# Four looked-up couples in place of three, with the schedule of folds and sums moved to suit, in an eight-core recommender kernel

**Profile.** One profiled execution on the slowest core, in us unless ns is written; L12 is line 12 of the kernel. 1 busy time (PEld: TensorE's weight loads), 2 busy tenths in 40 slices (PEclk: granted clock), 3 DMA queues, 4 the chain that ended last, 5 costly groups with the idle time before them and its releaser, 6 DMA issues.

```text
span 79.9 us, 1427 instructions; the slowest of 8 cores (75.9 to 79.9 us)
## 1 busy us (share of the span) xinstructions
PE 63.8 (80%) x352; PEld 33.3 (42%) x352; DVE 58.0 (73%) x86; ACT 53.5 (67%) x406; POOL 58.0 (73%) x83
## 2 busy tenths in 40 slices
PE   2992898989894938978289999688977999966881
PEld 2230794966742312332134333132222675551860
DVE  3059992006439899999467999999999999993310
ACT  6400101021297999999979599999999849997311
POOL 3587888878887730399999999999989998960000
PEclk9999999999999999999975899999999999999999
DMA  0497979769997978778687759549100000000000
GB/s 8 57 344 117 307 143 371 169 216 241 224 231 193 279 223 259 163 252 211 258 243 206 238 103 324 180 79 400 81 4 0 0 0 0 0 8 0 0 0 0
DMA packets 4444, 12.25 MB, mean 153 GB/s; under 512 B 1074, under 2 KB 1075, under 8 KB 4436
## 3 DMA queue, kind: packets, MB, share of 16 engines
q1 hardware_dynamic: 3604, 11.31, 47.7%
q0 software_dynamic: 832, 0.85, 6.0%
HBM read 12.16 MB, written 0.00 MB: 152 GB/s over the span
## 4 chain that ended last, share of the span: by engine, by line
POOL 33%; PE 23%; ACT 19%; issue 11%; DMA 7%; DVE 5%; ACTq 0%
POOL prod L281 18%; ACT prod L471 14%; POOL rows L273 13%; PE front_ps L333 7%; DMA rows<-tbl_dram,idx 4%; PE unit_ps L379 4%; DVE prod L516 4%; PE front_ps L395 3%; PE unit_ps L355 3%; PE unit_ps L439 2%; DMA idx<-ids_dram 2%; DVE z L531 1%; ACT field_t L460 1%; PE unit_ps L429 1%; ACT field_t L455 1%
## 5 line engine op out<-in xcount | busy, mean ns | idle before, releaser
L516 DVE TENSOR_TENSOR prod<-unit_ps,rows 128x896 f32<-128x896 f32 (+5 forms) x36 | 37.2, 1044 | 11.6 <-PE unit_ps L379 7.7
L471 ACT ACTIVATE prod<-prod 128x64 f32<-128x64 f32 x188 | 45.1, 245 | 0.0
L379 PE MATMUL unit_ps<-k_sb,field_t 64*128 64x448 f32 (+5 forms) x144 | 35.0, 587 | 7.6 <-ACT field_t L460 4.2
L471 ACT ACTIVATION_READ_ACCUMULATOR prod<-prod 128x1 f32 x188 | 35.8, 190 | 0.0
L273 POOL DMA_INDIRECT rows<-tbl_dram,idx x26 | 24.9, 959 | 7.0 <-POOL idle L300 4.1
L281 POOL TENSOR_TENSOR prod<-prod 128x320 f32<-128x320 f32 (+3 forms) x27 | 21.5, 807 | 4.9 <-DVE prod L516 4.5
L379 PEld LDWEIGHTS unit_ps<-k_sb,field_t 64*128 64x128 f32 x144 | 12.5, 197 | 22.1 <-issue 8.5
L531 DVE TENSOR_REDUCE z<-prod 128x8 f32<-128x256 f32 (+10 forms) x37 | 15.8, 442 | 0.0
L333 PE MATMUL front_ps<-ones,look_table 128*64 128x128 f32 x96 | 9.2, 373 | 0.0
L333 PEld LDWEIGHTS front_ps<-ones,look_table 128*64 128x64 f32 x96 | 8.3, 198 | 0.6 <-issue 0.4
L538 DVE TENSOR_TENSOR ones<-unit_ps,numbers 128x1024 f32<-128x1024 f32 x6 | 6.9, 1218 | 2.2 <-PE unit_ps L322 2.2
(11 more groups left out here) (34 smaller groups left out, 27.7 us busy)
## 6 DMA issues: line engine op xcount, KB each, us to landing
k_sb<-kmat_dram SPq DMA_DIRECT2D x14, 512.0 KB
look_table<-tbl_dram SPq DMA_DIRECT2D x3, 512.0 KB
w_sb<-w_dram SPq DMA_DIRECT2D x2, 512.0 KB
k_sb<-kmat_dram SPq DMA_DIRECT2D x3, 256.0 KB
w_pack<-w_dram SPq DMA_DIRECT2D x1, 516.0 KB, 5.3
rows<-tbl_dram,idx POOLq DMA_INDIRECT x26, 4.5
idx<-ids_dram SPq DMA_DIRECT2D x1, 20.0 KB, 1.8
look_idx<-look_ids_dram SPq DMA_DIRECT2D x1, 3.0 KB
```

Of the source, the lines that this page charges most:

```text
L379: last = nc.tensor.matmul(unit_ps[:, u % UNIT_SLOTS, n, 0:(r1 - r0) * EMBED], field_t[half, k, :], k_sb[half, cols], start=True, stop=True)
L471: last = nc.scalar.activation(terms, terms, ACT.Copy, accum_out=z[:, col:col + 1])
L516: nc.vector.tensor_tensor(prod[:, u % PROD_SLOTS, :, 0:r1 - r0, :].rearrange("p h r j -> p h (r j)"), unit_ps[:, u % UNIT_SLOTS, :, 0:n], ...
```

**Timings so far.**

| | before |
|---|---|
| time, median of 3 runs | 82.8 us (82.11 to 82.93) |
| the profiled execution: its time, its span | 81.72 us, 79.9 us |
| spans of the 8 cores | 75.9 to 79.9 us |
| TensorE, VectorE, ScalarE, GpSimd busy | 63.8, 58.0, 53.5, 58.0 us |
| gathers on GpSimd | 26, 24.9 us |
| folds on GpSimd, first and second | 27, 21.5 us; 9, 4.6 us |
| one-hot comparisons on VectorE | 6, 6.9 us |
| look-up matmuls on TensorE | 96, 9.2 us |
| bytes moved by DMA | 12.25 MB |

**Reference program.**

```python
e = jnp.stack([tbl_f[ids[:, f]] for f in range(32)], axis=1)      # (1024, 32, 64) f32
ROW, COL = np.triu_indices(32, k=1)                               # 496 pairs
p, q = e[:, ROW], e[:, COL]
kp = jnp.einsum('bpj,ipj->bpi', p, kernel)                        # kernel (64, 496, 64)
z = jnp.sum(kp * q, axis=-1)                                      # (1024, 496)
h = jnp.concatenate([z, dense_ctx], axis=1)                       # (1024, 512)
h = jnp.maximum(h @ W_top1 + b_top1, 0.0)                         # 512 x 512
h = jnp.maximum(h @ W_top2 + b_top2, 0.0)                         # 512 x 256
y = h @ W_top3                                                    # (1024, 1)
```

**Modification.** Couple 7 is looked up from whole tables too (the order of the fields is changed so that couple 7 has small tables), which leaves 24 gathers; the ids are spread over the partitions in three parts and other PSUM slots; the last two one-hot comparisons stand behind the product of unit 0; one zero matmul is added behind the spread ids; the first look-up comes ahead of the first transpose; folds go between the gathers from the 15th on in place of the 16th, beginning with unit 7 in place of unit 9, which makes folded units 7 to 35 (9 to 35 before); the units folded twice are every second one of units 16 to 35 (ten) in place of units 27 to 35 (nine); `prod` has 12 slots in place of 14; ScalarE's share of blocks, and how many units later it and VectorE sum a unit, are changed.

```diff
 
 
-ORDER = [0, 1, 2, 4, 3, 5, 7, 9, 6, 8, 11, 18, 10, 12, 13, 14, 15, 16, 17, 19] + list(range(20, 32))
+ORDER = [0, 1, 2, 4, 3, 5, 7, 9, 6, 8, 11, 18, 10, 12, 20, 22, 13, 14, 15, 16, 17, 19, 21] + list(range(23, 32))
 assert sorted(ORDER) == list(range(FIELDS))
-LOOKED = [1, 3, 5]
+LOOKED = [1, 3, 5, 7]
 LOOK_BLOCKS = 8
+
+ID_PARTS = [slice(0, 2 * 128), slice(2 * 128, 6 * 128), slice(6 * 128, 8 * 128)]
 LOOK_ROWS = LOOK_BLOCKS * P
 
...
 UNITS.insert(len(UNITS) + 1 - _n, (INNER, 0, BANK_BLOCKS))
 NUNITS = len(UNITS)
 FIRST_UNIT = [0] + [min(u for u, unit in enumerate(UNITS) if unit[0] == k) for k in range(1, PAIRS)] + [NUNITS]
-PROD_SLOTS = 14
+PROD_SLOTS = 12
 
 Z_OF = [2 * sum(r1 - r0 for _, r0, r1 in UNITS[:u]) for u in range(NUNITS + 1)]
...
 
 GATHERED = [f for f in range(FIELDS) if f // 2 not in LOOKED]
-FOLDS_FROM = 16
+FOLDS_FROM = 15
 IDLE = 3 * P
 
...
 
 EARLY, LAST = 1, 1
-BETWEEN = list(range(9, 9 + len(GATHERED) - FOLDS_FROM))
+BETWEEN = list(range(7, 7 + len(GATHERED) - FOLDS_FROM))
 BEHIND = list(range(BETWEEN[-1] + 1, NUNITS - LAST))
-TWICE = BEHIND[len(BEHIND) // 2:]
+TWICE = BEHIND[::2]
 FOLDED = BETWEEN + BEHIND
 ACT_SUMS_AFTER = {}
 for _u in range(NUNITS):
-    ACT_SUMS_AFTER.setdefault(min(_u + (2 if _u < 12 else 3), NUNITS - 1), []).append(_u)
+    ACT_SUMS_AFTER.setdefault(min(_u + (2 if _u < 8 else 4), NUNITS - 1), []).append(_u)
 ACT_BLOCKS, _owed = [], 0.0
 for _u, (_k, _r0, _r1) in enumerate(UNITS):
-    _share = (0 if _u < EARLY else 0.60 if _u < FIRST_UNIT[5] else 0.45 if _u < FIRST_UNIT[8] else 0.37 if _u < BEHIND[0]
+    _share = (0 if _u < EARLY else 0.70 if _u < FIRST_UNIT[5] else 0.55 if _u < FIRST_UNIT[8] else 0.37 if _u < BEHIND[0]
               else 0.34 if _u < NUNITS - LAST else 0.28)
     _owed += _share * (_r1 - _r0)
     ACT_BLOCKS.append(min(int(_owed + 0.5), _r1 - _r0 - 1))
     _owed -= ACT_BLOCKS[-1]
-FOLD_LAG = {u: 5 if u < BEHIND[0] else 6 if u < NUNITS - 8 else 5 if u < NUNITS - 6 else 4 if u < NUNITS - 4 else 3 for u in FOLDED}
+FOLD_LAG = {u: 4 if u < BEHIND[0] else 6 if u < NUNITS - 8 else 5 if u < NUNITS - 6 else 4 if u < NUNITS - 4 else 3 for u in FOLDED}
 DVE_SUMS_AFTER = {}
 for _u in range(NUNITS):
     DVE_SUMS_AFTER.setdefault(min(_u + FOLD_LAG.get(_u, 1), NUNITS - 1), []).append(_u)
...
 IN_FRONT = {u: [] for u in range(NUNITS)}
 for _k in range(1, PAIRS):
     if _k == 1:
-        IN_FRONT[0] += [("pair", 0), ("look", 1)]
+        IN_FRONT[0] += [("look", 1), ("pair", 0)]
     if _k in LOOKED:
 
         IN_FRONT[FIRST_UNIT[_k] + 1].append(("back", _k))
...
         turn_bank = turn_ps[:, 0:P]
 
-        ids_ps = [unit_ps[:, UNIT_SLOTS - 1, 0, 0:2 * P], unit_ps[:, UNIT_SLOTS - 1, 1, 0:(2 * len(LOOKED) - 2) * P]]
+        ids_ps = [unit_ps[:, 1, 0, 0:2 * P], unit_ps[:, 2, 0, 0:4 * P], unit_ps[:, 2, 1, 0:2 * P]]
         look_ps = front_ps[:, 0, :]
 
         def dve_blocks(u, half=EMBED):
...
 
             def spread_ids():
                 pe.wait_ge(ones_row_set, 1)
-                for n, cols in enumerate([slice(0, 2 * P), slice(2 * P, 2 * len(LOOKED) * P)]):
+                for n, cols in enumerate(ID_PARTS):
                     pe.wait_ge(look_row_set, n + 1)
                     nc.tensor.matmul(ids_ps[n], ones_row[:, :], look_row[:, cols],
                                      start=True, stop=True).then_inc(ids_spread, 1)
...
                     else:
                         pe.wait_ge(kept, TURNS.index(("pair", k)) + 1)
                     wait_pieces(("k", k_piece(K_AT[k + 1] - 1)))
-                if u == UNIT_SLOTS - 1:
+                if u == 1:
+                    pe.wait_ge(ones_found, 2)
+                if u == 2:
                     pe.wait_ge(ones_found, 2 * len(LOOKED))
                 if u >= UNIT_SLOTS:
                     pe.wait_ge(prod_done, u - UNIT_SLOTS + 1)
...
             pe.wait_ge(zeros_set, 1)
             warm(WARM_BEGIN)
             spread_ids()
+
+            nc.tensor.matmul(unit_ps[:, 0, 0, 0:2 * P], zeros[:, 0:P], zeros[:, 0:2 * P], start=True, stop=True)
             pe.wait_ge(ident_set, 1)
             for u in range(NUNITS):
                 for kind, n in IN_FRONT[u]:
...
                 last.then_inc(act_summed, 1)
 
             act.wait_ge(look_ids_loaded, 16)
-            for cols in [slice(0, 2 * P), slice(2 * P, 2 * len(LOOKED) * P)]:
+            for cols in ID_PARTS:
                 nc.scalar.copy(look_row[:, cols], look_idx[:, cols]).then_inc(look_row_set, 1)
             for u in range(NUNITS):
                 for turn in IN_FRONT[u]:
...
             def find_ones(n):
 
                 shape = [P, LOOK_BLOCKS, P]
-                dve.wait_ge(ids_spread, 1 if n < 2 else 2)
-                of_field = ids_ps[0][:, n * P:(n + 1) * P] if n < 2 else ids_ps[1][:, (n - 2) * P:(n - 1) * P]
+                part = max(i for i, cols in enumerate(ID_PARTS) if cols.start <= n * P)
+                dve.wait_ge(ids_spread, part + 1)
+                of_field = ids_ps[part][:, n * P - ID_PARTS[part].start:(n + 1) * P - ID_PARTS[part].start]
                 nc.vector.tensor_tensor(ones[:, n, :, :], of_field.unsqueeze(1).to_broadcast(shape),
                                         numbers[:, :].unsqueeze(2).to_broadcast(shape),
                                         ALU.is_equal).then_inc(ones_found, 1)
...
             dve.wait_ge(ids_loaded, 16)
             nc.vector.tensor_copy(numbers[:, :], idx[:, FIELDS:]).then_inc(numbers_set, 1)
             dve.wait_ge(numbers_set, 1)
-            for n in range(2 * len(LOOKED)):
+            for n in range(6):
                 find_ones(n)
             for u in range(NUNITS):
                 multiply(u)
+                if u == 0:
+                    find_ones(6)
+                    find_ones(7)
                 for n in DVE_SUMS_AFTER.get(u, []):
                     sum_unit(n)
             dve.wait_ge(w2_loaded, 16)
```

**Estimate beforehand.** Table and look-up waits bound the front to about 20 us; from about 30 us VectorE and ScalarE were nearly full, with GpSimd the chain to 59.7. Gains of 1.0 and 0.3 us: 82.8 - 1.3 = 81.5 us, range 79.9 to 83.3.

**Outcome.** The edit cost 3.7% of the run time.

| | before | after |
|---|---|---|
| time, median | 82.68 us (82.11 to 82.93, 4 runs) | 84.46 us (83.90 to 84.79, 4 runs) |
| ratio to before | 1 | 1.037 (95%: 1.022 to 1.053) |
| profiled execution: time, span | 81.72, 79.9 us | 84.38, 82.6 us |
| spans of the 8 cores | 75.9 to 79.9 us | 79.1 to 82.6 us |
| TensorE, VectorE, ScalarE, GpSimd busy | 63.8, 58.0, 53.5, 58.0 us | 71.7, 59.3, 55.9, 56.9 us |

The kernel became slower by 3.7%. The ratio is larger than that of the two medians (1.022) because it compares undisturbed runs alone, and the medians hold others too.

The account below looks back on a forecast made before the run.

Parts of the forecast that it names:

- The fourth look-up costs TensorE 1.97 us between 20 and 30 us, where it was idle for 2.9 us: TensorE, 20 to 30 us: the added look-up's 1.97 us was to hide mostly in 2.9 us of idle time.
- the strongest contrary case: ScalarE's 3.5 us and 1.97 us of look-up hit existing copy waits, 12 slots stall VectorE: 84.0 us; over 1% slower 0.17.
- with an unchanged share: End of kernel: ScalarE's last sums, 4.78 us from 65.80, follow GpSimd's second folds, their share unchanged.
- the 1.0 us that was to be won at the end: Behind unit 27: 4 second folds instead of 8 save GpSimd 2 us; half, 1.0 us, was credited to the end.
- ScalarE's eight more blocks: Before and around 30 us: about 8 more blocks of 245 + 190 ns, 3.5 us, on ScalarE; VectorE loses as many.
- The front gained: Front: first look-up ahead of the first transpose, its gather no longer awaited, was to gain 0.3 us.
- The two more comparisons: Behind unit 0: two one-hot comparisons, 2 x 1.22 us on VectorE, hidden where it waited 4.81 us.
- The fourth table: Loading: its 0.5 MB delays later pieces of weights by some 2 us; they were taken to arrive early enough.
- GpSimd began its folds: GpSimd's first fold was to come two units earlier, at about 29.7 us in place of 33.06.
- the count of its gathers and folds: GpSimd to unit 27: 9 gathers, 21 folds, 6 second folds, 29.9 us, ending at 59.6 us, no earlier than before.

**Why the prediction was wrong.**

Forecast was a gain of 1.3 us, to 81.5 us. Measured was a loss: 82.68 to 84.46 us, a ratio of 1.037.

**The main cause.** The changed kernel is slower because of the order of ScalarE's queue. Couple 7, now looked up, comes out transposed, so TensorE must transpose it back, and ScalarE must copy the result out of PSUM. That copy was put behind 28 sums, 6.68 us of them; TensorE stood for 4.24 us because couple 8 goes through the same single bank, and then ran at half clock (units 9 and 10 took 3.57 us in place of 1.88). At the end, sums running 4 units behind instead of 3 put 26 sums instead of 20 ahead of the copy of a block of `z`, and TensorE's wait grew from 0.70 to 2.10 us. With the same work in another order, the transpose back three units earlier and the later sums 3 units behind, the kernel took 80.96 us, 3.5 us less than the 84.46. With the transpose back moved alone it took 82.80; with the order left alone and the wait filled with matmuls of zeros, so that the clock stayed up behind it, 82.58. The kernel before took 82.3 to 82.7 us in these comparisons. In the profiled executions, on cores of the same mean granted clock, 0.957 or 0.958, the spans are 80.0 to 81.5 us in the changed kernel and 79.4 to 80.0 with the transpose back moved alone.

The transpose was ready at 27.37 us, and ScalarE copied it at 31.3 us, behind 6.68 us of sums that stand ahead of it in the program. The Trainium skill, "PSUM — Partial Sum Buffer", section "Engine vs sequencer instructions", states that the queues of ScalarE, VectorE and GpSimd are strictly first in, first out; the trace agrees. TensorE's granted clock was 1.00 from 24 to 30 us, fell to 0.50 behind the wait, and stayed at 1.00 from 30 to 40 us once the wait was filled. The Trainium skill, "TensorE: Matmul & The Clock Gate", section "What's actually happening", says that full clock is the state of a busy array and that an idle one goes back to half rate; these runs agree.

**The step that failed first** was "The fourth look-up costs TensorE 1.97 us between 20 and 30 us, where it was idle for 2.9 us". Its matmuls did take 1.97 us; on core 2 they set unit 5 back by 0.7 us against unit 4, of which 0.4 were won back by unit 8. What was put at nothing, by leaving it out, is what hangs on a look-up: a transpose back through the one bank and a copy in ScalarE's queue, 4.24 us of waiting and half clock behind it. The row of before that showed TensorE waiting 1.36 us for a copy of `field_t` was read only as the room for a loss in the strongest contrary case. Its 84.0 us came close to the measured time, but by adding the work on ScalarE and TensorE to a wait that was there, and not by the copy that the look-up brings. That case also feared the 12 product slots: with the fourth look-up alone undone and the 12 slots kept, the kernel took 80.29 us.

**The second step that failed** was that behind GpSimd's last folds ScalarE's last sums, 4.78 us, follow "with an unchanged share". The share was unchanged, but those were the sums between two copies, and there are 6.21 us of them now, because each sum runs one unit later. So the 1.0 us that was to be won at the end was not: on core 2 the stretch behind the last product grew by 0.7 us. With the later sums 3 units behind again (and the early transpose back kept) the time fell from 82.80 to 80.96 us, and on core 0 the stretch behind the last product from 12.2 to 10.1 us.

**ScalarE's eight more blocks** were priced at 245 + 190 ns each, 3.5 us, and taken as free. The price was too high, since those two rows of the trace overlap: a sum takes 0.24 us from start to start (28 of them 6.68 us), eight of them 1.9 us. They were not free: with the old shares alone the changed kernel took 83.36 us, 1.1 us less by the medians, and the four sums fewer ahead of the copy took 0.95 us off the wait.

**What held.** The front gained: on core 2 the product of unit 4 came 0.56 us earlier (0.3 us were forecast). The two more comparisons were hidden in a wait of VectorE; they ended at 16.03 us, and its next product still waited 0.84 us for TensorE. The fourth table delayed hardly a unit: waits for weights were at most 0.8 us on any core, and none on the slowest. GpSimd began its folds at 28.54 us (29.7 were forecast), then waited 3.24 us for the products that TensorE did not deliver; it was not the limit, so the count of its gathers and folds, from which the forecast was built, did not decide the time.

**What stays open.** The kernel with three look-ups (80.29 us), which still waits 1.62 us at the end, is no slower than the one with four in the better order (80.96 us), which waits 0.67; the two were timed in different comparisons. From unit 0 to unit 20 the first took 32.0 us on core 0 and the second 33.3; three cores of the second also waited 1.15 to 1.38 us for weights, which come later by one table. Putting the early sums off as well (81.14 us) only moved the wait. Whether the fourth look-up can pay with a smaller early share for ScalarE, or with a second transpose bank, wasn't tried, and no run isolates what the fewer second folds at the end give.

**What to carry to other kernels.**

When a change adds a step on another engine, count what stands ahead of it in that engine's queue at that place, and what the waiting engine could have done in the meantime; the length of the step itself says nothing. A copy that frees a single buffer for TensorE belongs ahead of bulk sums, and a "sums run n units behind" setting decides what lies between two such copies. Price a wait of TensorE in front of dense matmuls with the clock behind it: here filling a wait, with the delay nearly as long, gave 1.9 us by the medians.

**What was not expected of the hardware.**

Not every wait of the same length costs the clock. With the transpose back of couple 7 moved alone, the wait of 2.10 us at the end halved it on seven of the eight cores (the two matmuls of zeros behind it took 1.82 to 1.92 us) and left it up on core 1 (1.02 us). In the changed kernel six cores have the same wait, and it left the clock up on five of them (1.02 us); on core 4 the two matmuls took 1.47. In the kernel before, a wait of 1.8 us for the copy of couple 10 was followed by twelve matmul rows of 4.22 us on cores 0, 2 and 5, and of 2.53 us on cores 4, 6 and 7. What decides it was not settled.

In the changed kernel the slowest core kept a mean granted clock of 0.81 from 45 us to its end, with no wait of TensorE over 1.2 us there, and its units of 448 columns took 1.21 us in place of 1.02; core 0 had 0.81 too, and the other six had 1.00 from 45 to 70 us. Part of the 82.6 us of the slowest core, and of its 71.7 us of busy TensorE, is this. It is not the main cause of the slowdown: cores 3, 5, 6 and 7 of that execution, without it, took 81.3 to 81.5 us, where the slowest core of the kernel before took 79.9. Nor does filling the first wait remove it: no core of the profiled execution with the wait filled had a mean under 0.978, but in four of the five timed executions of that kernel some cores had 0.88. It is tied to the schedule in a way that no run explains: all four executions of the changed kernel have cores at a mean of 0.86 to 0.89, all ten with the old shares have cores at 0.85 to 0.87, with the transpose back moved alone 2 of 11 have cores under 0.9, and with the later sums 3 units behind as well none of four. So a part of what the better order gave to the slowest core may have come by this clock. The cause of the 0.81 was not settled.
